# Composed pairs behind the scan: four staging buffers in place of two, and two or three copies for each weight chunk

## The chip, the cores and the metric

The kernel runs on the 8 cores of one Trainium2 chip. Each core computes one of the 8 sequences (4096 tokens of width 1024); the cores share no data. The metric is the device time of the slowest core, in microseconds (us), as the median of several runs.

## What is computed

```python
# x: (8, 4096, 1024), one sequence for each core
h = layernorm(ln(x))                      # two layer norms in a row
v, o = h @ Wv + bv, sigmoid(h @ Wo + bo)
attn = normalised gated causal scores @ v # a scan over the sequence
x  = ln(x) + o * attn
h2 = layernorm(x)
x  = x + square(leaky(h2 @ W1 + b1)) @ W2 + b2      # W1: 1024 x 3072, W2: 3072 x 1024
x1 = x_in + ln(x)
W1c = sum_k w_k A1[idx_k] @ B1[idx_k]     # 32 of 256 experts, rank 64: 1024 x 4096
W2c = sum_k w_k A2[idx_k] @ B2[idx_k]     # 4096 x 1024
out = x1 + ln(gelu(ln(x1) @ W1c) @ W2c)
```

`W1c` is the composed weight: a product with inner size 32 x 64 = 2048. It is written to the scratch tensor `w1c_scr` in memory and is read back much later.

## The kernel before

All instructions are written out by hand, engine by engine, and joined by semaphores. The work of a core falls in stages:

1. The scan over 32 tiles of 128 tokens (`for k in range(NT)` on each engine), up to about 500 us. TensorE makes v and o of each tile, and between them blocks of the composed weight `W1c`.
2. The stretch behind the scan, about 500 to 585 us: the rest of the composed blocks, and the load of the next weight, `w1a`.
3. The first feed-forward network, 8 groups of 4 tiles: `up(g)` (line 886) and four times `down(u)` (line 903), TensorE all the time.
4. The composition of `W2c` and the second network (lines 923 and 1052).

**Composed blocks.** `W1c` has 64 blocks of 128 x 512, numbered j. `compose(j)` (line 750) is 16 matmuls of TensorE into a PSUM bank; `evac(j)` on ScalarE (line 1745) copies the bank to half of a staging buffer `wst`, in bf16. Two blocks make a pair p = j // 2 of 256 KB. `store_pair(p)` (line 1738) sends a pair to `w1c_scr` from ScalarE's DMA queue. It is issued after the copy of the first block of the next pair. There are two staging buffers, `wst[p % 2]`; the first copy of pair p waits on `s_cst2[p % 2]` until the store of pair p - 2 has landed. As the copy waits, everything behind it on ScalarE waits.

45 of the blocks (`NLOOP`) lie in the scan. Blocks 45 to 63 come behind it. There the results go in turn to three banks (`psD` and the two halves of `psA`), so `compose(j)` waits until block j - 3 is copied (`s_cev`).

**The next weight.** `w1a` comes in 8 chunks c of 128 x 3072 float32 (1.5 MB), through two buffers `w1st`. For each chunk ScalarE writes the scaled bf16 weight `w1a_b` (line 1823, `s_w1s`), and VectorE adds to the sum `accw` (lines 1380 and 1383, `s_w1a`). SP loads chunk c (line 406) when both have dealt with chunk c - 2. Between the chunks SP also transposes the rows `h2row` to `h2T` (line 350) and loads `xa` (line 343). ScalarE's program here is a chunk, two copies of blocks, and for c = 2 to 5 one `h2row` (line 1801). What is left of the 19 copies comes behind the eighth chunk.

**The gate to the next stage.** `up(0)` waits for `s_cev` at 64 (all blocks copied) and `s_w1s` at 8 (all chunks scaled), and for the first four transposes. Behind its third block stands `b1_cols`, which needs `hib` and `lob`, VectorE's split of `accw` (lines 1387 and 1391). POOL loads the weight `w2a_b` for `down`: two parts once block 55 is made and chunk 6 is scaled (line 607), four parts once block 63 is made (line 611). SP waits for the last stores of `wst` before it loads `b2bc` over that buffer (lines 416 to 418).

The copies of blocks and the chunks interleave by this loop of ScalarE:

```python
for c in range(8):
    a.wait_ge(s_w1st[c % 2], 16 * (c // 2 + 1))
    a.activation(w1a_b[:, c * HA:(c + 1) * HA], w1st[c % 2], AF.Copy, scale=...).then_inc(s_w1s, 1)
    for _ in range(2):
        if j < 64:
            evac(j)
            j += 1
    if 2 <= c < 6:
        rows_of_h2(c - 2)
```

Of the kernel before, what the change touches and what calls it, by code (L numbers as in the profile page):

```python
# [7 lines left out]
BF16 = mybir.dt.bfloat16  # L8
U32 = mybir.dt.uint32
AF = mybir.ActivationFunctionType  # L10
# [53 lines left out]
def build_program():  # L64
# [5 lines left out]
    def dint(name, shape, dt=F32):  # L70
        return nc.dram_tensor(name, shape, dt).ap()

    sem = nc.alloc_semaphore
# [18 lines left out]
    w1c_d = dint("w1c_scr", [128, 8 * FF], BF16)  # L92
# [41 lines left out]
    def arena(name, cols, dt, kb):  # L134
        return nc.alloc_sbuf_tensor_at(name, [128, cols], dt, offset=24544 + int(kb * 1024))[:, :]
# [26 lines left out]
    tks = arena("tks", 64, F32, 80)  # L162
    osc = arena("osc", 128, F32, 80.25)
    idb = arena("idb", 128, BF16, 196)
    wst = [arena(f"wst{p}", 1024, BF16, 196 + 2 * p) for p in range(2)]
    hT3 = [t.rearrange("p (c t) -> p c t", c=8) for t in hT]


# [84 lines left out]
    def cbank(j):  # L253
        return psD if j < NLOOP else tailb[(j - NLOOP) % 3]
# [15 lines left out]
    s_xst = [sem(f"s_xst{p}") for p in range(XR)]  # L270
# [5 lines left out]
    s_num, s_acc, s_rd, s_gt, s_sm, s_S, s_xb = (  # L276
        sem(n) for n in ("s_num", "s_acc", "s_rd", "s_gt", "s_sm", "s_S", "s_xb"))
    s_cmm, s_cev = sem("s_cmm"), sem("s_cev")
    s_cst2 = [sem(f"s_cst2_{p}") for p in range(2)]
    s_w1st = [sem(f"s_w1st{p}") for p in range(2)]  # L280
    s_w1s, s_w1a, s_hilo, s_b1m, s_b1p = (sem(n) for n in ("s_w1s", "s_w1a", "s_hilo", "s_b1m", "s_b1p"))
    s_w2a = [sem(f"s_w2a{p}") for p in range(6)]
# [40 lines left out]
    with nc.Block() as block:  # L323
        @block.sync
        def _(e):
# [32 lines left out]
            def load_xo(u):  # L358
                if u >= 2:
                    e.wait_ge(s_x1, u - 1)  # L360
                e.dma_start(xo[u % 2], x_d[u * 128:(u + 1) * 128, :]).then_inc(s_xo[u % 2], 16)
# [8 lines left out]
            for s in LOADS:  # L370
# [12 lines left out]
                c = u % 8  # L383
# [29 lines left out]
            for u in range(2):  # L413
                load_xr(u)
                load_xo(u)
            for p in range(2):
                e.wait_ge(s_cst2[p], 16 * 16)
            e.dma_start(b2bc, b2a_d.partition_broadcast(128)).then_inc(s_b2, 16)
            for g in range(NG):
                if g >= 1:  # L420
# [1277 lines left out]
        def _(a):  # L1698
# [36 lines left out]

            def store_pair(p):
                a.wait_ge(s_cev, 2 * p + 2)
                a.dma_start(w1c_d[:, p * 1024:(p + 1) * 1024], wst[p % 2]).then_inc(s_cst2[p % 2], 16)

            def evac(j):  # L1740
                a.wait_ge(s_cmm, j + 1)
                p, h = j // 2, j % 2
                if p >= 2 and h == 0:
                    a.wait_ge(s_cst2[p % 2], 16 * (p // 2))
                a.activation(wst[p % 2][:, h * 512:(h + 1) * 512], cbank(j), AF.Copy).then_inc(s_cev, 1)  # L1745
                if p >= 1 and h == 0:
                    store_pair(p - 1)

# [19 lines left out]
            for k in range(NT):  # L1768
                j = COMP0[k]
                a.wait_ge(s_oe, k + 1)  # L1770
                a.activation(ob, ob, AF.Tanh, scale=f32(0.5)).then_inc(s_th, 1)
                if k % 4 == 0 and k:
                    gates4(k // 4, 1)
                if j < COMP0[k + 1]:
                    evac(j)
                    j += 1
                if k % 4 == 3 and k + 1 < NT:
                    gates3((k + 1) // 4)
                    gates4((k + 1) // 4, 0)
                if k == 0:  # L1780
                    rows_of_h(5)
                    scale_a(0)
                    scale_a(1)
                if k + AHEAD < NT:
                    rows_of_h(k + AHEAD)
                if 1 <= k <= 3:
                    for q in range(2 * k, 2 * k + 2):
                        scale_a(q)
                if j < COMP0[k + 1]:
                    evac(j)  # L1790
                if k % 4 == 2 and k + 2 < NT:
                    gates1((k + 2) // 4)

            def rows_of_h2(u):
                a.wait_ge(s_rs2, u + 1)
                if u >= 2:
                    a.wait_ge(s_h2T[u % 2], 16 * (u // 2))
                else:
                    a.wait_ge(s_hT[u], 16 * 6)
                m = mv2[u % 2]  # L1800
                a.activation(h2row[u % 2], xa[u % 3], AF.Identity, bias=m[:, 4:5], scale=m[:, 3:4]).then_inc(s_h2, 1)
# [17 lines left out]
            j = NLOOP  # L1819
            a.wait_ge(s_o, NT)  # L1820
            for c in range(8):
                a.wait_ge(s_w1st[c % 2], 16 * (c // 2 + 1))
                a.activation(w1a_b[:, c * HA:(c + 1) * HA], w1st[c % 2], AF.Copy,
                             scale=cst[:, C_G2 + c:C_G2 + c + 1]).then_inc(s_w1s, 1)
                for _ in range(2):
                    if j < 64:
                        evac(j)
                        j += 1
                if 2 <= c < 6:
                    rows_of_h2(c - 2)  # L1830
            while j < 64:
                evac(j)
                j += 1
            store_pair(31)
            a.wait_ge(s_b1p, 1)
            for g in range(NG):
# [176 lines left out]
```

## Time and profile before

| | us |
|---|---|
| median of 3 runs | 2250.64 |
| lowest and highest of them | 2246.59, 2254.3 |
| the profiled execution | 2246.71 |
| span of its slowest core (core 5), first to last instruction | 2245.2 |
| spans of its other cores | 2236.7 to 2243.2 |
| TensorE busy in that span | 2174.3 (97%) |
| ScalarE busy | 808.2 (36%) |
| VectorE busy | 1394.3 (62%) |

The traced execution is 1.5 us longer than its slowest core's span, and 3.9 us below the median of the three runs. Times in the rows are counted from the start of the core's span. A row of a timeline gives the start, the duration, the engine, the line, the operation, output<-input, the count, and in brackets the idle time before it and who ended it.

### The profile page before, as it was taken

To read this page: it belongs to the slowest core of one execution; us is meant where nothing else is said; L and a number is where in the kernel's file an instruction comes from. 1 tells how busy PE (TensorE), PEld (TensorE's weight loads), DVE (VectorE), ACT (ScalarE), POOL (GpSimd) and SP (SyncE) were. 2 spreads that over 40 slices of the span, in tenths; PEclk is the share of its full clock that TensorE was granted. 3 is DMA by queue.
4 is the path that set the end of the run, shared out by engine and by line. 5 is a ranking of instruction groups with operands and counts; after the bars stand their busy time and mean duration, and the time that the engine had idled before them with its cause. 6 is when DMAs were issued, how large, how long until landed. Compare 5 with 4: busy or idle time off the path is not lost.

```text
span 2245.2 us, 32349 instructions; the slowest of 8 cores (2236.7 to 2245.2 us)
## 1 busy us (share of the span) xinstructions
PE 2174.3 (97%) x10276; PEld 988.0 (44%) x10276; DVE 1394.3 (62%) x2197; ACT 808.2 (36%) x1091; POOL 357.0 (16%) x443
## 2 busy tenths in 40 slices
PE   7899999998899999999999999999999999999997
PEld 3344444443344444444444444444444444444443
DVE  4688666654466656656655755666566675555554
ACT  4644333324435435435436211144444441111111
POOL 1221112102132322322322421000000000000000
PEclk9999999999999999999999999999999999999999
DMA  9775556569953443543434888373744555444443
GB/s 244 211 190 143 130 134 146 120 161 275 215 145 105 142 135 100 141 138 98 141 111 171 193 189 197 94 190 85 168 109 100 160 156 192 169 181 174 170 172 110
DMA packets 234360, 348.29 MB, mean 155 GB/s; under 512 B 105297, under 2 KB 170833, under 8 KB 227537
## 3 DMA queue, kind: packets, MB, share of 16 engines
q1 hardware_dynamic: 212594, 272.80, 41.1%
q0 software_dynamic: 14688, 56.63, 13.2%
q10 hardware_dynamic: 6912, 16.78, 2.0%
q8 instruction: 87, 1.43, 0.3%
q14 instruction: 79, 0.65, 0.1%
HBM read 252.85 MB, written 109.05 MB: 161 GB/s over the span
## 4 chain that ended last, share of the span: by engine, by line
PE 89%; DMA 5%; DVE 2%; issue 1%; ACT 1%; POOL 1%; SPq 0%; DVEq 0%; ACTq 0%; POOLq 0%
PE psC L923 9%; PE psA L923 9%; PE psC L886 7%; PE psA L903 7%; PE psD L750 7%; PE psB L903 6%; PE psC L1052 6%; PE psA L1052 6%; PE psA L675 4%; PE psB L675 4%; PE psD L886 4%; PE psE L886 4%; PE psD L923 4%; PE psE L923 4%; DMA w1c_scr<-wst 3%; PE psE L1052 2%
## 5 line engine op out<-in xcount | busy, mean ns | idle before, releaser
L531 POOL TENSOR_TENSOR mva<-mva,powc 128x1 f32<-128x1 f32 x64 | 46.2, 721 | 986.5 <-DVE mva L1167 986.5
L750 PE MATMUL psD<-blk,resw 128*128 128x512 bf16 x832 | 188.0, 379 | 6.1 <-ACT wst L1745 3.8
L886 PE MATMUL psC<-h2T,w1a_b 128*128 128x512 bf16 x768 | 175.3, 382 | 7.0 <-ACT wst L1745 7.0
L1456 DVE SCALAR_TENSOR_TENSOR prel<-prel 128x512 f32<-128x512 f32 x192 | 134.0, 718 | 56.5 <-ACT prel L1850 55.9
L903 PE MATMUL psB<-w2a_b,mT 128*128 128x512 bf16 x768 | 168.4, 379 | 0.0
L903 PE MATMUL psA<-w2a_b,mT 128*128 128x512 bf16 x768 | 168.4, 379 | 0.0
L1930 ACT ACTIVATE pb<-pb,mva 128x1024 f32<-128x1024 f32 x32 | 39.7, 1241 | 261.5 <-POOL mva L533 261.5
L750 PEld LDWEIGHTS psD<-blk,resw 128*128 128x128 bf16 x832 | 81.0, 98 | 105.5 <-issue 8.4
L886 PEld LDWEIGHTS psC<-h2T,w1a_b 128*128 128x128 bf16 x768 | 75.5, 98 | 99.2 <-issue 11.3
L675 PE MATMUL psA<-wv_b,hT 128*128 128x512 bf16 x512 | 116.8, 381 | 0.0
L675 PE MATMUL psB<-wo_b,hT 128*128 128x512 bf16 x512 | 115.7, 379 | 0.0
L903 PEld LDWEIGHTS psB<-w2a_b,mT 128*128 128x128 bf16 x768 | 75.2, 98 | 90.6
L903 PEld LDWEIGHTS psA<-w2a_b,mT 128*128 128x128 bf16 x768 | 75.1, 98 | 90.7
L923 PE MATMUL psA<-xraw,w1p 128*128 128x512 bf16 x384 | 93.8, 379 | 4.2 <-DVE cu L1481 4.2
L886 PE MATMUL psD<-h2T,w1a_b 128*128 128x512 bf16 x384 | 90.7, 379 | 4.9 <-ACT prel L1850 4.9
L923 PE MATMUL psC<-xraw,w1p 128*128 128x512 bf16 x384 | 93.3, 379 | 0.0
L1855 ACT ACTIVATE mT<-prel 128x512 bf16<-128x512 f32 x96 | 60.2, 627 | 90.6 <-DVE prel L1456 90.6
L886 PE MATMUL psE<-h2T,w1a_b 128*128 128x512 bf16 x384 | 90.7, 379 | 0.0
L1220 DVE TENSOR_TENSOR ob<-psB,bop 128x1024 f32<-128x1024 f32 x32 | 39.1, 1223 | 82.3 <-PE psB L675 82.3
L525 POOL TENSOR_TENSOR mv<-mv,powc 128x2 f32<-128x2 f32 x32 | 45.0, 1408 | 273.3 <-DVE mv L1162 273.3
L1052 PE MATMUL psC<-w2g,gT 128*128 128x512 bf16 x384 | 87.3, 384 | 0.8 <-ACT pb L1880 0.8
L1806 ACT ACTIVATE yb<-yb,mvb 128x1024 f32<-128x1024 f32 x32 | 39.7, 1240 | 134.3 <-POOL mvb L533 134.3
(278 smaller groups left out, 3889.2 us busy)
## 6 DMA issues: line engine op xcount, KB each, us to landing
g_scr<-gst SPq DMA_DIRECT2D x64, 512.0 KB, 4.0
gT<-g_scr SPq DMA_DIRECT2D x16, 2048.0 KB, 7.4
xs<-x SPq DMA_DIRECT2D x32, 512.0 KB, 6.7
xb_scr<-xs SPq DMA_DIRECT2D x32, 512.0 KB, 5.8
xa<-xb_scr SPq DMA_DIRECT2D x32, 512.0 KB, 3.9
xr<-xb_scr SPq DMA_DIRECT2D x32, 512.0 KB, 4.7
xo<-x SPq DMA_DIRECT2D x32, 512.0 KB, 5.1
x_scr<-x SPq DMA_DIRECT2D x32, 512.0 KB, 5.9
```

The lines of the kernel that those rows point to most:

```text
L525: e.tensor_tensor(m[:, 4:6], m[:, 2:4], powc, op=ALU.pow).then_inc(*po.up())
L531: e.tensor_tensor(m[:, 3:4], m[:, 2:3], powc[:, 0:1], op=ALU.pow).then_inc(*po.up())
L675: mm = e.matmul(ps[:, n * 512:(n + 1) * 512], hT[t % 6][:, c * 128:(c + 1) * 128], w[:, c * 1024 + n * 512:c * 1024 + (n + 1) * 512], star ...
L750: mm = e.matmul(cbank(j), resw[:, (i // 4) * 8192 + q * 512 + (i % 4) * 128:(i // 4) * 8192 + q * 512 + (i % 4 + 1) * 128], blk[n % 2][:, ...
L886: mm = e.matmul(fcb[j % 4], w1a_b[:, c * HA + fb * 128:c * HA + (fb + 1) * 128], h2T[g % 2][:, c * 512:(c + 1) * 512], start=(c == 0), sto ...
L903: mm = e.matmul(psAB[u % 2][:, n * 512:(n + 1) * 512], mT[:, fb * 512 + i * 128:fb * 512 + (i + 1) * 128], w2a_b[:, fb * 1024 + n * 512:fb ...
L923: mm = e.matmul(bank[:, 0:n], lhs(i), rhs[:, i * n:(i + 1) * n], start=(first and i == 0), stop=(i == k - 1), skip_group_check=not first)
L1052: mm = e.matmul(bank, lhs(i), rhs(i), start=(first and i == 0), stop=(i == 15), skip_group_check=not first)
L1456: v.scalar_tensor_tensor(pr, pr, 0.01, pr, op0=ALU.mult, op1=ALU.max).then_inc(s_lk, 1)
L1806: a.activation(yb[u % 2], yb[u % 2], AF.Identity, bias=m[:, 4:5], scale=m[:, 3:4]).then_inc(s_yn, 1)
L1855: a.activation(mT[:, (fb - 1) * 512:fb * 512], prel[(i - 1) % 4], AF.Square).then_inc(s_sqa, 1)
L1930: a.activation(t, t, AF.Identity, bias=m[:, 4:5], scale=m[:, 3:4]).then_inc(s_yn5, 1)
```

## The change

Pairs 24 to 31 go through four staging buffers, `wst[p % 4]`; the two new ones lie where `xs5` (a tile buffer of the scan, used for the last time by tile 23) was. Pairs below 24 keep `p % 2`. Pairs 26 and 27 wait only until the last store from `xs5` has landed, pairs 28 to 31 for the store of pair p - 4. Pairs 24 and 25 wait, as before, for the stores of pairs 22 and 23. ScalarE copies 2, 2, 3, 2, 3, 2, 3 and 2 blocks behind the eight chunks, 19 in all, so that none is left behind the eighth.

```diff
-    wst = [arena(f"wst{p}", 1024, BF16, 196 + 2 * p) for p in range(2)]
+    wst = [arena(f"wst{p}", 1024, BF16, (196, 198, 132, 134)[p]) for p in range(4)]
...
-            for p in range(2):
-                e.wait_ge(s_cst2[p], 16 * 16)
+            for p in range(4):
+                e.wait_ge(s_cst2[p], 16 * (14, 14, 2, 2)[p])
             e.dma_start(b2bc, b2a_d.partition_broadcast(128)).then_inc(s_b2, 16)
...
             def store_pair(p):
                 a.wait_ge(s_cev, 2 * p + 2)
-                a.dma_start(w1c_d[:, p * 1024:(p + 1) * 1024], wst[p % 2]).then_inc(s_cst2[p % 2], 16)
+                b = p % 2 if p < 24 else p % 4
+                a.dma_start(w1c_d[:, p * 1024:(p + 1) * 1024], wst[b]).then_inc(s_cst2[b], 16)
 
             def evac(j):
                 a.wait_ge(s_cmm, j + 1)
                 p, h = j // 2, j % 2
-                if p >= 2 and h == 0:
-                    a.wait_ge(s_cst2[p % 2], 16 * (p // 2))
-                a.activation(wst[p % 2][:, h * 512:(h + 1) * 512], cbank(j), AF.Copy).then_inc(s_cev, 1)
+                b = p % 2 if p < 24 else p % 4
+                if 2 <= p < 26 and h == 0:
+                    a.wait_ge(s_cst2[b], 16 * (p // 2))
+                if p in (26, 27) and h == 0:
+                    a.wait_ge(s_xst[5], 16 * 3)
+                if p in (28, 29) and h == 0:
+                    a.wait_ge(s_cst2[b], 16 * 13)
+                if p in (30, 31) and h == 0:
+                    a.wait_ge(s_cst2[b], 16)
+                a.activation(wst[b][:, h * 512:(h + 1) * 512], cbank(j), AF.Copy).then_inc(s_cev, 1)
                 if p >= 1 and h == 0:
                     store_pair(p - 1)
...
-                for _ in range(2):
+                for _ in range((2, 2, 3, 2, 3, 2, 3, 2)[c]):
                     if j < 64:
                         evac(j)
                         j += 1
```

In the order of the instructions only ScalarE's rows move. The first place is ScalarE from the third to the fifth chunk (`w1st` to `w1a_b`); `wst_154` and `wst_155` are the two old staging buffers, `wst_156` and `wst_157` the new ones, and the lines 1745, 1738, 1801 and 1823 of before are 1753, 1739, 1809 and 1831 now. Before:

```order
L1823 ACTIVATE w1a_b<-w1st_156,cst_sb 128x3072
L1745 ACTIVATE wst_154<-psA 128x512
L1745 ACTIVATE wst_155<-psA 128x512
L1738 DMA w1c_scr<-wst_154 128x1024
L1801 ACTIVATE h2row_169<-xa_166,mva_93 128x1024
L1823 ACTIVATE w1a_b<-w1st_157,cst_sb 128x3072
L1745 ACTIVATE wst_155<-psD 128x512
L1745 ACTIVATE wst_154<-psA 128x512
L1738 DMA w1c_scr<-wst_155 128x1024
L1801 ACTIVATE h2row_170<-xa_167,mva_94 128x1024
L1823 ACTIVATE w1a_b<-w1st_156,cst_sb 128x3072
```

With the change:

```order
L1831 ACTIVATE w1a_b<-w1st_158,cst_sb 128x3072
L1753 ACTIVATE wst_154<-psA 128x512
L1753 ACTIVATE wst_155<-psA 128x512
L1739 DMA w1c_scr<-wst_154 128x1024
L1753 ACTIVATE wst_155<-psD 128x512
L1809 ACTIVATE h2row_171<-xa_168,mva_93 128x1024
L1831 ACTIVATE w1a_b<-w1st_159,cst_sb 128x3072
L1753 ACTIVATE wst_156<-psA 128x512
L1739 DMA w1c_scr<-wst_155 128x1024
L1753 ACTIVATE wst_156<-psA 128x512
L1809 ACTIVATE h2row_172<-xa_169,mva_94 128x1024
L1831 ACTIVATE w1a_b<-w1st_158,cst_sb 128x3072
```

Block 51 stands one chunk earlier, and blocks 52 and 53 (pair 26) go to a buffer of their own.

The second place is ScalarE from the eighth chunk to the first row of `up(0)`. Before:

```order
L1823 ACTIVATE w1a_b<-w1st_157,cst_sb 128x3072
L1745 ACTIVATE wst_155<-psA 128x512
L1745 ACTIVATE wst_154<-psD 128x512
L1738 DMA w1c_scr<-wst_155 128x1024
L1745 ACTIVATE wst_154<-psA 128x512
L1745 ACTIVATE wst_155<-psA 128x512
L1738 DMA w1c_scr<-wst_154 128x1024
L1745 ACTIVATE wst_155<-psD 128x512
L1738 DMA w1c_scr<-wst_155 128x1024
L1850 ACTIVATE prel_171<-psC,b1p 128x512
```

With the change:

```order
L1831 ACTIVATE w1a_b<-w1st_159,cst_sb 128x3072
L1753 ACTIVATE wst_157<-psA 128x512
L1739 DMA w1c_scr<-wst_156 128x1024
L1753 ACTIVATE wst_157<-psD 128x512
L1739 DMA w1c_scr<-wst_157 128x1024
L1858 ACTIVATE prel_173<-psC,b1p 128x512
```

Two copies stand behind the eighth chunk, where there were five.

## Rows read from the trace of the kernel before

**Rows 1.** The page's head and its first part: span, engines, busy time.
```profile
span 2245.2 us, 32349 instructions; the slowest of 8 cores (2236.7 to 2245.2 us)
PE 2174.3 (97%) x10276; PEld 988.0 (44%) x10276; DVE 1394.3 (62%) x2197; ACT 808.2 (36%) x1091; POOL 357.0 (16%) x443
```

**Rows 2.** The chain that ended last, 480 to 620 us: start, duration, what.
```profile
486.39 3.45 PE psD L750 x16
...
516.33 13.42 DMA w1c_scr<-wst
```

**Rows 3.** Who waited for whom, 497 to 590 us: total, times, longest.
```profile
ACT wst L1745 <- DMA w1c_scr<-wst: 40.9, 8, 9.7
...
PE psA L750 <- ACT wst L1745: 8.4, 5, 4.7
PE psC L886 <- ACT wst L1745: 7.0, 1, 7.0
...
PE psD L750 <- ACT wst L1745: 3.8, 4, 1.5
```

**Rows 4.** Timeline of ScalarE, core 5.
```profile
516.26 0.60 ACT L1745 ACTIVATE wst<-psD 128x512 bf16<-128x512 f32 x1 [2.68 <-DMA w1c_scr<-wst]
...
529.83 0.60 ACT L1745 ACTIVATE wst<-psA 128x512 bf16<-128x512 f32 x1 [9.73 <-DMA w1c_scr<-wst]
...
531.54 2.84 ACT L1823 ACTIVATE w1a_b<-w1st,cst_sb 128x3072 bf16<-128x3072 f32 x1
...
583.67 0.60 ACT L1745 ACTIVATE wst<-psA 128x512 bf16<-128x512 f32 x1 [8.74 <-DMA w1c_scr<-wst]
...
584.17 0.60 ACT L1745 ACTIVATE wst<-psD 128x512 bf16<-128x512 f32 x1
```

**Rows 5.** Timeline of TensorE, core 5.
```profile
530.58 5.30 PE L750 MATMUL psA<-blk,resw 128*128 128x512 bf16 x16 [4.71 <-ACT wst L1745]
535.71 3.62 PE L750 MATMUL psD<-blk,resw 128*128 128x512 bf16 x16
...
574.58 3.61 PE L750 MATMUL psD<-blk,resw 128*128 128x512 bf16 x16 [0.65 <-ACT wst L1745]
585.24 5.37 PE L886 MATMUL psC<-h2T,w1a_b 128*128 128x512 bf16 x16 [7.04 <-ACT wst L1745]
...
595.10 3.62 PE L886 MATMUL psC<-h2T,w1a_b 128*128 128x512 bf16 x16
```

**Rows 6.** Timeline of VectorE: chunks 5, 6 and 7 of `w1a` as they land.
```profile
549.38 3.42 DVE L1383 SCALAR_TENSOR_TENSOR accw<-w1st,cst_sb,accw 128x3072 f32<-128x3072 f32 x1 [2.87 <-DMA w1st<-w1a]
557.95 3.42 DVE L1383 SCALAR_TENSOR_TENSOR accw<-w1st,cst_sb,accw 128x3072 f32<-128x3072 f32 x1 [5.15 <-DMA w1st<-w1a]
564.89 3.42 DVE L1383 SCALAR_TENSOR_TENSOR accw<-w1st,cst_sb,accw 128x3072 f32<-128x3072 f32 x1 [3.52 <-DMA w1st<-w1a]
```

**Rows 7.** Timeline of SP's queue: the issues of the loads of chunks 6 and 7.
```profile
546.03 0.36 SPq L406 DMA_DIRECT2D w1st<-w1a  x1
...
554.18 0.50 SPq L406 DMA_DIRECT2D w1st<-w1a  x1
```

**Rows 8.** DMA queues, 495 to 610 us (ScalarE's: packets, MB, share), and stores to landing.
```profile
q10 hardware_dynamic: 1584, 2.88, 6.9%
...
w1c_scr<-wst ACTq DMA_DIRECT2D x11, 256.0 KB, 9.4
```

**Rows 9.** Busy time by stretch; behind the engines the clock, DMA share, GB/s.
```profile
530.00:545.00 15.00, 12.37 (x48) 4.95 (x48) 5.42 (x6) 9.90 (x8) 0.81 (x2) 0.89 1.05 231
```

**Rows 10.** The weight of `down`: last issues on POOL, landing, and first use.
```profile
578.74 2.97 POOL L611 DMA_DIRECT2D w2a_b<-w2a  x4 [13.69 <-PE psD L750]
...
DMA to landing us min/median/max: 18.4/30.0/37.8
...
629.63 10.52 PE L903 MATMUL psA<-w2a_b,mT 128*128 128x512 bf16 x48
```

**Rows 11.** Timeline of TensorE on core 0, the second longest.
```profile
535.50 3.62 PE L750 MATMUL psD<-blk,resw 128*128 128x512 bf16 x16
...
583.37 6.54 PE L886 MATMUL psC<-h2T,w1a_b 128*128 128x512 bf16 x16 [6.50 <-ACT wst L1745]
```

More of the change, by code:

```diff
@@ L278, in build_program @@
     s_cmm, s_cev = sem("s_cmm"), sem("s_cev")
-    s_cst2 = [sem(f"s_cst2_{p}") for p in range(2)]
+    s_cst2 = [sem(f"s_cst2_{p}") for p in range(4)]
     s_w1st = [sem(f"s_w1st{p}") for p in range(2)]
```

## The prediction

> **What bounds the kernel now.** I read the page's head first: TensorE is busy for 97% of the span [rows 1], so a change can only pay where TensorE stands still, or by making it run at its higher clock. The waits behind the scan, from 497 to 590 us, then say where it stands still: 8.4 us before blocks in `psA`, 3.8 us before blocks in `psD`, and 7.0 us before the first matmul of `up(0)`, all on ScalarE's copies to `wst`; and ScalarE's copies in turn waited 40.9 us, in 8 waits, on stores of `wst` [rows 3]. The chain of waits shows why: between two steps of TensorE at its own pace (16 matmuls, one block, in 3.45 us) stands one store after another, the longest 13.42 us [rows 2]. With two staging buffers a pair waits for the store of the pair before the last, and since a store is issued only with the next pair's first copy, there is really one store in the air at a time. From pair 24's first copy at 516.26 to pair 31's at 583.67 [rows 4] that makes 67.4 us for 7 pairs, 9.6 us each, where TensorE needs 6.9 us for a pair.
>
> The timeline of ScalarE shows what that holds up: the copy of block 50 (pair 25) comes at 529.83 after 9.73 us of waiting for pair 23's store; the copy of block 62 (pair 31) comes at 583.67 after 8.74 us, block 63's follows at 584.17 [rows 4]. TensorE stops twice for longer. It resumes with block 53 at 530.58 after 4.71 us, and its last block, 63, starts at 574.58, so it is made at 578.2; `up(0)` starts at 585.24, 1.07 us behind block 63's copy, after 7.04 us of idling [rows 4, 5]. Between the two stops it loses the rest, 8.4 + 3.8 - 4.7 = 7.5 us in eight short stops [rows 3].
>
> **What stays.** Pairs 24 and 25 still wait for the stores of pairs 22 and 23. So the 13.42 us store and the 9.73 us wait before block 50 stand as they are [rows 2, 4], and so does TensorE's restart at 530.58. Its first block takes 5.30 us there, at a granted clock that averages 0.89 over 530 to 545 (of the two levels, part of it at 1.2 GHz) [rows 5, 9]. Nothing of the change acts before this point. Nothing is taken away either: the same 19 copies, 8 chunks, 11 stores.
>
> **Blocks 53 to 63.** From block 54 at 535.71 [rows 5] there are 10 blocks. With three banks, block j needs block j - 3 copied. Following ScalarE's new order by hand: block 51 is copied right behind 50, block 52 behind chunk 3 at 535, block 53 as it is made (536), blocks 54, 55, 56 behind chunk 4 as they are made, the last at 546.4. None of these copies waits for a store: pair 26 and 27 take `xs5`, free since tile 23's store. Pair 28 (block 56, 546) needs pair 24's store, issued at 530.4; pair 29 (block 58, 553) needs that of pair 25, issued at 535; pairs 30 and 31 have stores issued at about 541 and 547. Each has 16 to 20 us, and the longest in the trace took 13.42 us. So the 40.9 us of waiting on stores shrink to the two that stand, and TensorE runs its 10 blocks on end: 535.71 + 10 x 3.45 = 570.2, where it was 578.2.
>
> **The gate.** Block 63's copy follows at 570.4 and `up(0)` 1.07 us later, at 571.5. That is 585.24 - 571.5 = **13.7 us** earlier, if the chunks of `w1a` allow it.
>
> **The clock.** The first block of `up(0)` took 5.37 us after the stop of 7.04 us, against 3.62 us for the same 16 matmuls at 595.10 [rows 5]. A short stop costs nothing after it: the block behind 0.65 us of idling took 3.61 us [rows 5]. Now only about 1.2 us lies ahead of `up(0)`, so these **1.75 us** go too. Sum 15.5 us. Core 0, where the restart takes longer, gives the same: 535.50 + 34.5 + 1.3 = 571.3 against 583.37, 12.1 us, and 6.54 - 3.62 = 2.9 us, together 15.0 [rows 5, 11].
>
> **The chunks of the next weight.** This is the cover that has to hold. Chunk 5 is loaded when chunk 3 is scaled, and this was at 531.54 + 2.84 = 534.4 [rows 4]; one more copy (0.5 us) now stands ahead of it: 534.9. Chunk 5 landed at 549.38 [rows 6], a load of 15.0 us. Chunk 7 is loaded when ScalarE and VectorE (3.42 us) have dealt with chunk 5: it was issued at 554.18 and landed at 564.89, 10.7 us [rows 6, 7]. With the sum S of the two loads, chunk 7 lands at 534.9 + 3.4 + S = 538.3 + S, which is 564.0 by the trace's S = 25.7. Chunk 6, issued at 546.03 before [rows 7], goes out at about 541.5. It need not disturb: chunk 7 followed it by 6.9 us [rows 6], and 549.9 + 2 x 6.9 = 563.7. Behind chunk 7 stand its scaling (2.84) and two copies (0.6 until the second can start), so block 63's copy is held only if chunk 7 lands after 570.4 - 3.4 = 567.0, S over 28.7. The slack is 3 us.
>
> What eats the slack: transfers move forward. By 564 us two more stores (pairs 28 and 29) are on their way. The queue of the stores held 6.9% of the engines for 115 us with 11 stores [rows 8], 0.72 us of all engines each: 1.4 us. POOL's first two parts of `w2a_b` start when chunk 6 is scaled, some 3.5 us earlier, and may take half the engines: 1.7 us. Sum 3.1 us against 3.0. I take 0.3 us for it, a little over the 0.1 of the difference, as the two estimates are rough. Below, it is nothing; above, see the rivals. VectorE's `hib` and `lob` for `b1_cols` are ready some 8.9 us after chunk 7 lands, at 573 to 576, and `b1_cols` comes 5.2 us into `up(0)`, at 576.7: they cost nothing, and would cost about what chunk 7 is late beyond that.
>
> **Behind it.** TensorE has no other idle time worth naming in the first network, so the gain stays whole if nothing else becomes late. Next in line is `w2a_b` for `down`. Its last four parts are issued when block 63 is made; from 578.74 + 2.97 the slowest landed within 37.8 us, by 619, and `down(0)` began at 629.63 [rows 10]. Now they are issued 8.0 us earlier (by 611) and needed 15.2 us earlier (614.4): 3 us are left, and most parts are needed later than that. Nothing. On SP the wait for the last stores now covers four semaphores and ends some 13 us earlier too; only `b2bc` and group 1's transposes are queued behind it.
>
> **Sum.** 13.7 + 1.75 - 0.3 = 15.2 us. The profiled execution, 2246.71 us, would be 2231.5. The median shown lies 3.9 us above it; from 2250.64 the forecast is **2235.4 us**.
>
> **Rivals.**
>
> *A. The transfers bound the stretch.* The DMA engines are full here: a share of 1.05 from 530 to 545 us [rows 9]. More stores in flight take time from the chunks. If each of the two loads is stretched by the whole 3.1 us, and one store more (0.72 us) lies in front of each, S is 25.7 + 6.2 + 1.4 = 33.3: chunk 7 lands at 571.6, `up(0)` starts 3.4 + 1.1 us later at 576.1, and the gain is 9.1 + 1.75 = 10.9 us: 2239.7 us. For it: the full engines. Against it: what has to move before chunk 7 lands is nearly the same work as before. The Trainium skill (DMA: Bandwidth & Descriptors, Issuing engines are not separate DMA queues) says that DMAs issued from SP, ACT and POOL run on the same 16 engines and interleave, so that more of them buy no bandwidth; by that rule alone, A would be the likelier case; the full share of the row agrees with it, yet what is bought here is not bandwidth but the end of a wait for a landing.
>
> *B. The same chain, taken further, is no gain or a loss.* ScalarE scales a chunk only behind its copies, a load waits for that scaling, and now up to three copies stand there, with TensorE's blocks ahead of each. If loads stretch under this, the stretch is set by them and not by TensorE: the gain falls under 0.3% (6.75 us, about what a measurement of this kernel can tell from none) from S = 37.4, is nothing from S = 44.2 (22 us a load), and the kernel is slower by over 0.3% from S = 51, loads of over 25 us. At 26 us a load `up(0)` starts at 594.8, 7.8 us later than now by the clock's 1.75: 2258 us. For it: chunk 5 took 15.0 us as it is. Against it: both loads would have to take half as long again as chunk 5's, with the same bytes to move.
>
> *C. More than forecast.* Pair 23's store lands earlier than after 13.42 us, as it depends on what flies beside it. Without the stop before block 53, 4.71 + 1.7 us more: 2229 us.
>
> *D. The change does not do what it says,* because a wait remains: pair 28 or 29 still late on a store. That needs a store of over 16 us; at 20 us pair 28 is 4 us late and the gain about 11 us. I count it with A.
>
> **How the numbers follow.** Forecast 0.73. A (with D) 0.14, C 0.03, B 0.10, of which 0.03 is a loss of more than 0.3%. So faster is 0.88 (A lies on this side, less 0.02 for its end), same 0.09 (the rest of B and that end), slower 0.03. The range reaches from C, 2229, to 2242, past A by the 3 us that the runs before scatter; beyond lie B and little else.
>
> **What would show it.** In the profile after: the copies of `wst` wait on stores for some 12 us behind the scan and no longer 41, with the wait before block 50 still there; TensorE's blocks from 54 on follow at 3.45 us; `up(0)` starts within 2 us of block 63's end, some 14 us earlier, and its first 16 matmuls take about 3.6 us; chunk 7 lands at 564 to 567; no wait before `down(0)`. Wrong would be: chunk 7 behind 568 with ScalarE waiting for `w1st` (A, B); a wait for a store at pair 28 or 29 (D); a new idle time of TensorE before `b1_cols` or `down(0)`.

## The result, and the profile after

The changed kernel took 2241.57 us (median of 11 runs) against 2246.59 us for the kernel before (median of 11), 5.0 us less. The ratio is 0.9971, 95% interval 0.996 to 0.9982: a gain of 6.5 us, interval 4 to 9 us, where 15.2 us were forecast. One run of the changed kernel, 2351.47 us with the cores of one die at a lower clock, is left out of the ratio. Run once more on another chip the changed kernel gave 0.9953 (0.9935 to 0.9972), 10.7 us. So the change is faster, but the first measurement falls just short of the 0.3% that the prediction took as its bar, and the second is past it.

The median lies in the stated range of 2229 to 2242 us by 0.4 us, and that is luck. The forecast was counted down from the median of three runs, 2250.64 us, and the eleven runs put the kernel before some 4 us lower; from 2250.64 us the gain of 6.5 us would give 2244.1 us, outside the range. Only about half of the forecast gain is there.

The page's head after; it answers to [rows 1]:

```profile
span 2239.5 us, 32351 instructions; the slowest of 8 cores (2223.8 to 2239.5 us)
PE 2174.2 (97%) x10276; PEld 988.1 (44%) x10276; DVE 1394.7 (62%) x2197; ACT 807.9 (36%) x1091; POOL 356.9 (16%) x443
```

Core 5 is again the slowest, 5.7 us shorter than before. The waits from 497 to 590 us answer to [rows 3]:

```profile
DVE accw L1383 <- DMA w1st<-w1a: 23.1, 7, 5.7
ACT w1a_b L1831 <- DMA w1st<-w1a: 13.9, 5, 4.5
ACT wst L1753 <- DMA w1c_scr<-wst: 12.5, 2, 9.4
```

The copies' waits on stores fell from 40.9 us in eight to 12.5 us in two; the two are pairs 24 and 25, as they had to be. TensorE's timeline on core 5 answers to [rows 5], with the brackets telling who ended each stop:

```profile
529.99 5.75 PE L750 MATMUL psA<-blk,resw 128*128 128x512 bf16 x16 [4.53 <-ACT wst L1753]
535.58 3.62 PE L750 MATMUL psD<-blk,resw 128*128 128x512 bf16 x16
539.03 3.62 PE L750 MATMUL psA<-blk,resw 128*128 128x512 bf16 x16
543.31 3.61 PE L750 MATMUL psA<-blk,resw 128*128 128x512 bf16 x16 [0.67 <-DMA blk<-b1t,idxu]
...
567.48 3.62 PE L750 MATMUL psD<-blk,resw 128*128 128x512 bf16 x16
573.69 3.61 PE L886 MATMUL psC<-h2T,w1a_b 128*128 128x512 bf16 x16 [2.60 <-DMA h2T<-h2row]
...
612.71 1.89 PE L886 MATMUL psC<-h2T,w1a_b 128*128 128x512 bf16 x8 [1.39 <-ACT prel L1858]
...
620.65 9.22 PE L903 MATMUL psA<-w2a_b,mT 128*128 128x512 bf16 x42 [1.31 <-DVE mT L1461]
...
660.79 3.62 PE L886 MATMUL psC<-h2T,w1a_b 128*128 128x512 bf16 x16
```

The reader is to see four stops that the kernel before did not have: block 56 for its gather, `up(0)` for a transpose, and two in group 0. On core 0 the gather costs more, and the clock is lower behind it (5.29 us for a block of 16 matmuls, at a granted clock of 0.76 on the mean from 533 to 540 us):

```profile
533.24 5.29 PE L750 MATMUL psA<-blk,resw 128*128 128x512 bf16 x16 [2.96 <-DMA blk<-b1t,idxu]
```

One core is too little here, as each of these stops falls differently on each. So I took three starts from every core's timeline: block 45, `up(0)` (first block of group 0) and `up(1)`. Means over the 8 cores, in us; the last three columns are TensorE's idle time from block 47 on by what ended it. The stop for `wst` directly ahead of `up(0)` is not in the column for `wst`: it was 7.0 us on the mean before, and 0.9 and 0.6 us in the two executions of the changed kernel.

| | block 45 to up(0) | group 0 | both | up(1) to end | for wst | for blk | for h2T |
|---|---|---|---|---|---|---|---|
| before | 84.3 | 86.5 | 170.8 | 1574.2 | 9.3 | 0.0 | 0.0 |
| changed | 75.4 | 86.6 | 162.0 | 1574.1 | 2.7 | 2.6 | 1.1 |
| changed, again | 75.3 | 87.4 | 162.7 | 1575.4 | 2.8 | 2.2 | 2.0 |

Each row is one execution. The two of the changed kernel differ by 0.1 and 0.8 us in the two stages, so a difference of 1 us tells little here.

So the mean core gains 8.8 us between block 45 and `up(1)` and nothing behind it. The slowest of eight cores, which is the metric, shows a bit less or more of it by chance: core 5 was 10.3 us ahead at `up(1)` (671.07 before, 660.79 now) and 5.7 us at the end. Of the other 4.6 us, 2.9 went in a stage that the change doesn't touch, where VectorE sums the second composed weight:

```profile
1779.93 1.62 PE L923 MATMUL psA<-xraw,w1p 128*128 128x512 bf16 x4 [2.60 <-DVE cu L1481]
...
1808.19 1.02 PE L923 MATMUL psA<-xraw,w1p 128*128 128x512 bf16 x4 [2.24 <-DVE cu L1481]
...
1834.80 1.87 PE L923 MATMUL psA<-xraw,w1p 128*128 128x512 bf16 x4 [2.28 <-DVE cu L1481]
```

These three waits are 7.1 us here; on the eight cores of the same execution they are 2.6 to 7.3 us. Before they were 4.2 us on core 5 and 2.9 to 6.5 us on the eight. With means of 1574.2 and 1574.1 us for all that follows `up(1)`, I take them for scatter and no effect.

### The profile page after: what moved, and what is told of

Its sections match the earlier page's. It is cut to its first block, busy times and chain, and to the rows that moved or that the text cites. A ratio compares the mean times of both kernels' runs of the same rounds, so it can differ in the third digit from the quotient of the medians.

```text
span 2239.5 us, 32351 instructions; the slowest of 8 cores (2223.8 to 2239.5 us)
## 1 busy us (share of the span) xinstructions
PE 2174.2 (97%) x10276; PEld 988.1 (44%) x10276; DVE 1394.7 (62%) x2197; ACT 807.9 (36%) x1091; POOL 356.9 (16%) x443
## 4 chain that ended last, share of the span: by engine, by line
PE 88%; DMA 6%; DVE 2%; issue 2%; ACT 1%; POOL 1%; SPq 0%; DVEq 0%; ACTq 0%; POOLq 0%
PE psC L923 9%; PE psA L923 9%; PE psD L750 7%; PE psA L903 7%; PE psC L886 7%; PE psB L903 6%; PE psC L1052 6%; PE psA L1052 6%; PE psA L675 4%; PE psB L675 4%; PE psD L923 3%; PE psE L923 3%; PE psD L886 3%; PE psE L886 3%; PE psE L1052 2%; PE psD L1052 2%
## 5 line engine op out<-in xcount | busy, mean ns | idle before, releaser
L1052 PE MATMUL psC<-w2g,gT 128*128 128x512 bf16 x384 | 86.5, 382 | 0.8 <-ACT pb L1888 0.8
```

The source lines that it names most:

```text
L1052: mm = e.matmul(bank, lhs(i), rhs(i), start=(first and i == 0), stop=(i == 15), skip_group_check=not first)
```

## The experiments

The theory after the result: behind the scan the 16 DMA engines are full until `w2a` has landed. The stores' latency was the bound only as long as one store was in the air at a time; without it, whatever else is due lands late: the gathers of `blk`, the transposes, and in group 0 the transposes again. The queues from 495 to 610 us (packets, MB, share of the 16 engines) and some transfers (KB each, median us to landing), first the changed kernel:

```profile
q1 hardware_dynamic: 7893, 19.23, 57.6%
q0 software_dynamic: 2864, 6.64, 37.1%
q10 hardware_dynamic: 1584, 2.88, 8.4%
...
w1st<-w1a SPq DMA_DIRECT2D x7, 1536.0 KB, 11.8
w2a_b<-w2a POOLq DMA_DIRECT2D x6, 1024.0 KB, 37.4
...
h2T<-h2row SPq DMA_TRANSPOSE x6, 15.9
```

and the kernel before:

```profile
q1 hardware_dynamic: 6929, 18.90, 53.6%
q0 software_dynamic: 3179, 7.31, 41.4%
...
w1st<-w1a SPq DMA_DIRECT2D x7, 1536.0 KB, 10.5
w2a_b<-w2a POOLq DMA_DIRECT2D x6, 1024.0 KB, 26.5
...
h2T<-h2row SPq DMA_TRANSPOSE x5, 8.4
```

Both sum to over 100%, with about the same bytes (28.85 MB in the changed kernel, 29.18 MB before). A share near 1 says that the engines had packets in hand, not how much they moved: on core 5 the changed kernel moved 334 GB/s at a share of 1.10 from 545 to 560 us, and 179 GB/s at 1.08 from 590 to 610 us. In the changed kernel the transposes land in 15.9 us and not 8.4, as medians of six and of five; the four that `up(0)` needs took 12.5, 14.7, 10.8 and 17.1 us, against 11.3, 8.4, 7.7 and 5.7 before.

With the gathers it is only in part that they land late. The last of the four that block 56 waits for is issued 25.1 us behind the start of block 45 in both kernels. On core 5 it landed at 43.9 us before, where block 56 started at 47.1 us; in the changed kernel block 56 starts as it lands, at 45.6 us. It came 1.7 us later, and it is needed sooner. The rival was that each stop has its own cause and can be taken away by itself.

**Buffers only** (four buffers, two copies for each chunk).

```diff
-                for _ in range((2, 2, 3, 2, 3, 2, 3, 2)[c]):
+                for _ in range(2):
```

> Four staging buffers, but two copies for each chunk as before, so three blocks are left behind the eighth chunk. In the changed kernel's profile the time from block 45 to up(0), as a mean over the 8 cores, is 75.4 us (84.3 before). Theory (stores were the bound up to block 56, now gathers, transposes and chunks are): here blocks 62 and 63 wait for copies that stand behind chunk 7, so up(0) comes some 4 to 5 us later than in the changed kernel: 79 to 80 us, and 0.9985 to 0.999 of before. Rival (the number of copies is of no account, the buffers are all): 75 to 76 us.

Measured: block 45 to `up(0)` 80.0 us, ratio 0.9977 (0.9961 to 0.9993). The theory's value. Half of the stretch's gain is the buffers', and the other half needs the copies to be out of the way of the last chunks.

**Copies only** (two buffers, 19 copies spread over the chunks).

```diff
-                for _ in range(2):
+                for _ in range((2, 2, 3, 2, 3, 2, 3, 2)[c]):
```

> Two staging buffers, with 2, 2, 3, 2, 3, 2, 3, 2 copies for the chunks. Theory: with two buffers one store is in the air at a time and sets the pace, so block 45 to up(0) stays at 83 to 85 us and the time within 0.1% of before. Rival (the chunks' waits in ScalarE's order were the bound): 78 to 80 us and 0.2% faster.

Measured: 83.8 us, as the theory has it, but group 0 88.5 and the ratio 1.004 (1.0011 to 1.0068): slower, not the same. On the mean the stretch is no longer than before; group 0 is 2.0 us longer, and what follows `up(1)` 3.2 us, which is within the scatter of single executions (1573.2 to 1578.1 us over all the kernels here). The stretch is long on cores 0 and 1 alone, 88.2 and 90.1 us. The waits of core 1, 497 to 590 us:

```profile
ACT wst L1745 <- DMA w1c_scr<-wst: 41.1, 7, 12.0
DVE accw L1383 <- DMA w1st<-w1a: 33.4, 5, 11.8
```

On that core the second wait was 19.1 us before. I read it so that a third copy that waits for a store holds the next chunk's scaling, and so its load, back; no run takes this apart. That is what the change would have been without its buffers.

**New buffers first** (pairs 24 and 25 take the new ones, so that they don't wait for the stores of 22 and 23).

```diff
-                b = p % 2 if p < 24 else p % 4
+                b = p % 2 if p < 24 else (p + 2) % 4
```

with the waits to match. 

> As the changed kernel, but pairs 24 and 25 take the two new buffers, so no pair behind the scan waits for the stores of 22 and 23. ScalarE's wait of 9.45 us before block 50 goes, and with it TensorE's stop before block 53 (4.5 us and a slow block). Theory (the gathers of the last eight blocks land at about 543 us and hold block 56 anyway): block 45 to up(0) 73 to 75 us, only 1 to 2 us less than the changed kernel, and TensorE now waits 4 to 8 us for blk. Rival (that stop is the bound, nothing is behind it): 67 to 69 us, 6 to 8 us less and 0.3% faster than the changed kernel.

Measured: 74.9 us, ratio 0.996 (0.9937 to 0.9982). TensorE's stop for `wst` went from 2.7 to 0.1 us, that for `blk` from 2.6 to 5.7 us. On core 5:

```profile
PE psA L750 <- DMA blk<-b1t,idxu: 6.8, 1, 6.8
```

One wait in place of the other, as the theory says. So the stop before block 53, which I had called the floor of the stretch, was not the only one.

**Late stores** (the eight stores of pairs 24 to 31 behind block 63).

```diff
-                if p >= 1 and h == 0:
+                if 1 <= p < 25 and h == 0:
                     store_pair(p - 1)
...
-            store_pair(31)
+            a.wait_ge(s_cev, 64)
+            for p in range(24, 32):
+                store_pair(p)
```

> The changed kernel with the stores of pairs 24 to 31 issued behind block 63's copy and no waits for them before (eight stores of the right size; those of pairs 24 to 27 send the contents of later pairs, so that part of the composed weight is wrong). It takes 6 stores out of the stretch and puts them beside group 0. Theory (transfers bind: stores in the air delay gathers, transposes and chunks): chunk 7 lands 2 us or more earlier, the waits for blk and h2T shrink, block 45 to up(0) 72 to 74 us, but up(0) to up(1) grows from 86.6 us. Rival (stores cost the others nothing): 75 to 76 us and no other change.

Measured: block 45 to `up(0)` 72.2 us, 3.2 less than the changed kernel, and group 0 99.5 us, 12.9 more; ratio 1.0003 (0.9985 to 1.0022). The waits of core 1, 560 to 680 us:

```profile
ACT h2row L1805 <- DMA h2T<-h2row: 16.8, 1, 16.8
...
PE psC L886 <- ACT prel L1856: 12.9, 1, 12.9
```

ScalarE waits 16.8 us for one transpose before it may write the next row, the copies of PSUM behind it wait too, and then TensorE. But the transpose is late first of all by the program: SP waits for the last stores, which land late when eight are issued together, before it loads `b2bc`, and group 1's transposes stand behind that load. SP's waits on core 1, 555 to 625 us:

```profile
SPq L417 <- DMA w1c_scr<-wst: 33.2, 4, 26.6
```

It was 13.9 us in the changed kernel. So the first of these transposes goes out 102.7 us behind block 45's start on core 5, and not 92.9. Once issued it landed in 15.9 to 20.5 us on the eight cores, against 17.9 to 20.2: no slower. What speaks for the theory in this run is the stretch ahead of it, where `blk` fell from 2.6 to 0.8 us and `h2T` from 1.1 to 0.0; the 12.9 us of group 0 do not. The changed kernel shows the same wait of ScalarE smaller (core 5, 596 to 680 us):

```profile
ACT h2row L1809 <- DMA h2T<-h2row: 6.4, 2, 5.3
```

and there TensorE's stop behind ScalarE's copy `prel` is 1.39 us, where it is 12.9 us here.

**Rows late** (group 0's last two rows behind ScalarE's 24 copies). The condition of the rows gains `and (g or fb < 15)`, and behind the loop stands:

```diff
+                if g == 0:
+                    rows_of_h2(6)
+                    rows_of_h2(7)
```

> The changed kernel, but in group 0 ScalarE makes the rows of tiles 6 and 7 behind the copies of the 24 blocks and not between them, so a late transpose can't hold the copies of PSUM. Theory (the second half of the missing gain is group 0: rows wait for the transposes that the full DMA engines make late, 86.6 us from up(0) to up(1) where TensorE's own work is some 85): up(0) to up(1) 84.9 to 85.3 us on all cores, everything else as in the changed kernel, so 1 to 2 us less. Rival (group 0's extra time is something else): no difference.

Measured: group 0 87.0 us, ratio 0.9974 (0.9955 to 0.9992). The theory's number missed: taking the rows out of the copies' way is no help by itself. Two other waits took their place. From the waits of core 7, 585 to 700 us, TensorE's alone and then (585 to 680 us) all engines':

```profile
PE psA L903 <- DVE mT L1461: 3.5, 1, 3.5
...
DVE st L1150 <- DMA xa<-xb_scr: 5.8, 1, 5.8
```

VectorE's statistics wait 5.8 us (2.4 to 5.8 us on the eight cores) for the load of `xa` that stands behind the transposes on SP, and TensorE waits 1.2 to 3.5 us for `mT` before `down(0)` on seven of them.

The wait for `mT` has a part that no DMA queue explains, and the changed kernel has it too. VectorE and POOL on its core 5:

```profile
617.62 2.88 DVE L1461 TENSOR_TENSOR mT<-prel 128x512 bf16<-128x512 f32 x1
617.62 5.10 POOL L567 TENSOR_TENSOR xr<-xr,b2bc 128x1024 f32<-128x1024 f32 x2
```

At other times this instruction of VectorE takes 0.69 us. Where it starts together with POOL's addition of `b2bc` to `xr`, it takes 2.88 or 2.89 us, on every core of both kernels. Before, the addition began 1.0 to 4.0 us ahead of `down(0)`, and only core 3 stopped for `mT` (0.56 us). In the changed kernel it begins 0.3 to 0.9 us ahead, and all eight cores stop, for 0.6 to 1.3 us. The 2.2 us that the instruction takes longer are more than any of these stops. The addition comes later probably because VectorE's last statistics do: ScalarE's rows waited 4.8 us on the mean for transposes, and 1.2 us before.

**Gathers early** (new buffers first, and the last four gathers issued when block 47 is made).

```diff
-            for j in range(max(NLOOP, 48), 52):
-                gather_after(j)
+            e.wait_ge(s_cmm, 48)
+            for i in range(4):
+                gather_b(7, i)
```

> Pairs 24 and 25 in the new buffers (as in the run before), and POOL issues the four gathers of the last eight blocks together when block 47 is made, not one behind each of blocks 48 to 51 (about 4, 8, 11 and 14 us earlier). Theory (one pool of DMA engines serves all): the waits for blk go or shrink to 2 us, but the chunks of w1a and the transposes get later, so block 45 to up(0) 70 to 73 us and group 0 no shorter than 87 us; block 45 to up(1) 158 to 161 us against 162. Rival (the gathers are bound by when they are issued, the engines have room): block 45 to up(0) 67 to 68 us and group 0 unchanged at 86.6.

Measured: 75.8 us, group 0 87.5, both 163.3; ratio 0.997 (0.9948 to 0.9992). Worse than the theory's 158 to 161, and far from the rival's 67. `blk` fell from 5.7 to 4.1 us only, and `wst` and `h2T` came back with 1.4 us each. The last gather went out 7 to 10 us earlier than in the run with the new buffers first, and took 26.2 to 29.0 us to land where it had taken 18.1 to 20.1 us (cores 4 to 7). It landed 43 to 44 us behind block 45's start, where it had landed at 43 to 45 us. This is the plainest sign that the engines, and not the time of issue, set the landing.

**w2a late** (all six parts behind block 63).

```diff
-            e.wait_ge(s_cmm, 56)
+            e.wait_ge(s_cmm, 64)
             for q in (4, 5):
```

> The changed kernel with the first two parts of w2a issued with the other four, when block 63 is made (some 10 us later). Theory (the transposes ahead of up(0) are late because w2a's first parts are on the engines with them): no core waits for h2T at up(0), block 45 to up(0) 74 to 75 us; but w2a lands later, and group 0 with down(0) pays it back: up(0) to up(1) 87 to 90 us. Rival (w2a and the transposes don't meet): h2T waits of 2 to 6 us on one or two cores stay.

Measured: `h2T` 0.0 on all cores, block 45 to `up(0)` 74.1 us, group 0 89.8 us, both 163.9; ratio 0.996 (0.9925 to 0.9995). As the theory says: the wait for the transpose goes and is paid back, by stops for `w2a` of 2.0 us on the mean. On core 0, 560 to 700 us:

```profile
PE psA L903 <- DMA w2a_b<-w2a: 4.0, 1, 4.0
```

**Rows late and gathers early together.** 

> e5 and e6 together. Theory: what the early gathers win is kept since group 0 no longer waits: block 45 to up(1) 156 to 159 us and 0.5% faster than before. Rival (engines full, the wait only moves, to w2a or to the transposes ahead of up(1)): 160 to 162 us, no better than the changed kernel.

Measured: both stages 161.4 us, ratio 0.9969 (0.9952 to 0.9987). The rival's case: no better than the changed kernel.

**Half chunks** (chunks 2 to 7 of `w1a` by half).

```diff
-                e.dma_start(w1st[c % 2], w1a_d[c * 128:(c + 1) * 128, :]).then_inc(...)
+                e.dma_start(w1st[c % 2][:, 0:HA // 2], w1a_d[c * 128:(c + 1) * 128, 0:HA // 2]).then_inc(...)
```

> The changed kernel with chunks 2 to 7 of w1a loaded by half (1536 of 3072 columns, 0.75 MB and not 1.5 MB; the other half of the buffers keeps the chunk before, so the weight is wrong). All instructions and waits stay, 4.7 MB of transfers go. Theory (the full DMA engines are the bound behind the scan): pair 23's store, the gathers and the transposes all land sooner, the waits for blk, wst and h2T fall from 2.6 + 2.7 + 1.1 us to under 2 us together, block 45 to up(0) 67 to 70 us and not 75.4, group 0 85 to 86 us. Rival (each transfer has a fixed latency, or TensorE is the bound by then): 73 to 75 us.

Measured: 69.4 us, `wst` 0.1, `blk` 1.6, `h2T` 0.0 us; both stages 155.7; ratio 0.9941 (0.9925 to 0.9957). With 4.7 MB fewer and no other edit, pair 23's store no longer stops TensorE and the gathers land sooner, though neither was touched: the store landed in 2.0 to 7.0 us (six cores) and not 10.6 to 14.4 (seven cores of the changed kernel), the last gather in 11.4 to 15.1 us (four cores) and not 17.2 to 21.3 (three). This is what tells full engines from fixed latencies. Group 0 stayed at 86.3 us: its stops are those of the changed kernel, 0.7 us for `prel` and 1.2 us for `mT` on the mean, and none is for `w2a`.

**xr late** (four loads of 0.5 MB moved from before `up(0)` to behind the transposes of tiles 4 and 5).

```diff
-            for u in range(2):
-                load_xr(u)
-                load_xo(u)
...
                     if u + 3 < NT:
                         load_xa(u + 3)
+                    if u == 5:
+                        for v in range(2):
+                            load_xr(v)
+                            load_xo(v)
```

> The changed kernel with SP's four loads of xr and xo for tiles 0 and 1 (2 MB, needed only behind down(0)) moved from before up(0) to behind the transposes of tiles 4 and 5. Theory (full engines; group 0's rows wait for transposes): group 0 falls from 86.6 to 85 to 86 us, the rest stays; less than 0.1% in all, since w2a still fills the engines. Rival (w2a alone fills them): no difference in group 0.

Measured: group 0 84.8 us on the mean, 84.1 on four of the cores, against 86.6 and 87.4; block 45 to `up(0)` 73.6; ratio 0.9965 (0.9952 to 0.9978). Here is the gain that the rows could not give. The 1.8 us in the stretch ahead are scatter in the main: TensorE's stop before block 53 is shorter by 1.1 us on the mean, ahead of the moved loads. Those of group 0 have two sources. Group 1's second transpose landed in 14.1 to 18.6 us and not 18.5 to 26.1, and the stops for `prel` fell from 0.6 to 0.2 us on the mean. The stops for `mT` fell by more, from 1.1 to 0.2 us: POOL's addition needs `xr`, so it now begins 0.6 to 3.4 us behind the start of `down(0)` on seven cores, and none of these stops. On core 1 it still begins ahead of `down(0)`, together with the instruction that writes `mT`, and the stop is there:

```profile
607.21 5.09 POOL L568 TENSOR_TENSOR xr<-xr,b2bc 128x1024 f32<-128x1024 f32 x2
607.22 2.88 DVE L1462 TENSOR_TENSOR mT<-prel 128x512 bf16<-128x512 f32 x1
610.25 2.10 PE L904 MATMUL psA<-w2a_b,mT 128*128 128x512 bf16 x9 [1.31 <-DVE mT L1462]
```

So by the traces the larger part of the gain is that POOL's addition moved out of VectorE's way, and the smaller that less stood in front of the transposes. No run moves the addition alone.

**The change again, and new buffers first together with the later loads of xr.** 

> The changed kernel once more, beside the next one on the same chip. Theory (full engines, a gain of about 9 us on the mean core, of which the slowest of eight shows 6 to 9): 0.996 to 0.9975 of before; block 45 to up(0) 75 to 76 us, group 0 86 to 87 us, TensorE waiting 2 to 3 us each for blk and for wst. Rival (the first profile was a lucky or unlucky one): block 45 to up(0) 72 or 78 us.

> Pairs 24 and 25 in the new buffers and the four loads of xr and xo behind the transposes of tiles 4 and 5, together. Theory: group 0 at 84.8 to 85.5 us as with the later loads alone, block 45 to up(0) 73 to 75 us, since new_first trades the stop for pair 23's store against the wait for blk; 0.1 to 0.2% faster than the changed kernel on the same chip (0.995 to 0.996 of before). Rival (the two gains add up, 1 us each): block 45 to up(0) under 73 us.

Measured on one chip: the changed kernel 0.9953 (0.9935 to 0.9972) with 75.3 and 87.4 us, the combination 0.9939 (0.9914 to 0.9964) with 75.3 and 85.1 us, `blk` 6.1, `wst` 0.1. The changed kernel came out faster than the 0.996 to 0.9975 expected, with the stages as expected but for group 0's 0.4 us more; the combination missed its 73 to 75 us for the stretch by 0.3, and the rival's 73 by more. The sum of the stages is 2.3 us less, while the times (2244.06 and 2240.9 us) are not told apart by their intervals. This is the best of the kernels here that compute the whole result, by a margin that was not settled: `xr` late by itself was not run on that chip (0.9965 on another).

## Why the forecast was half right

1. **What bounds the kernel: right.** The stores' serial chain set the stretch, and it went: `wst` waits of 12.5 us were forecast as some 12, pairs 28 and 29 did not wait (rival D is out), block 54 started at 535.58 and block 63 at 567.48, so that at 3.45 us a block it was made at 570.9 and not at 570.2; 0.67 us of that is core 5's wait for `blk` at 543.31.
2. **The gate: a leg left out.** `up(0)` was put at 571.5 on the condition of the chunks alone. Chunk 7 landed at 566.44 by VectorE's row, within the 564 to 567 of the forecast, and held nothing:

```profile
566.44 3.42 DVE L1383 SCALAR_TENSOR_TENSOR accw<-w1st,cst_sb,accw 128x3072 f32<-128x3072 f32 x1 [4.62 <-DMA w1st<-w1a]
```

   But the gate has a third leg, the transposes, which the code names and the sum left out. Core 5 waited 2.6 us for one where 1.2 us were foreseen, and `up(0)` came at 573.69: 2.2 us late, 1.5 of them here and the rest from step 1. Core 1 waited 6.5 us and lost the clock as well (6.34 us for its first 16 matmuls).
3. **"TensorE runs its 10 blocks on end": a size off.** Mean idling for `blk` was 2.6 us, with single stops of 3.0 to 4.4 us on five cores. The gathers were in no step of the forecast.
4. **The clock's 1.75 us: right in itself** (`up(0)`'s first 16 matmuls took 3.61 us on core 5), and given back within group 0 by the stops of 1.39 us for `prel` and 1.31 us for `mT`. Group 0 took 87.1 us on core 5 (85.8 before), and 86.6 on the mean (86.5). "TensorE has no other idle time worth naming in the first network, so the gain stays whole" is the step that failed: next in line were the transposes that share the engines with `w2a`, by way of ScalarE's rows, and `mT` beside POOL's addition. The sum for `w2a` was off too: its last part took 50.9 us to land and not 37.8, and came at 624.7 on core 5, 6.8 us behind the start of `down(0)`, where 3 us to spare were forecast. It stopped TensorE on core 4 alone, for 0.8 us, because the parts are needed one after the other.
5. **The slack sum was of the right kind and aimed at the wrong transfers.** The loads of chunks 5 and 7 took 16.8 and 11.5 us on core 5, S = 28.3, where the rows gave 25.7 and the sum for what moved forward 3.1 more. But I let the moved transfers weigh on the chunks only. SP's queue shows where they fell as well (core 5, changed kernel: start, duration of the issue):

```profile
537.64 5.95 SPq L350 DMA_TRANSPOSE h2T<-h2row  x1
543.74 3.25 SPq L343 DMA_DIRECT2D xa<-xb_scr  x1
547.14 1.50 SPq L406 DMA_DIRECT2D w1st<-w1a  x1
```

   Chunk 6's load was to go out at 541.5; the issues ahead of it took 9.2 us, and it went at 547.14.
6. **Rival A had most of the cause.** It gave 10.9 us of gain with full engines, and the two measurements are 6.5 and 10.7 us. Its path by way of chunk 7 was not what happened. The Trainium skill (DMA: Bandwidth & Descriptors, Issuing engines are not separate DMA queues) says that DMAs issued by ScalarE, SP and GpSimd run on the same 16 engines and interleave. The trace agrees: the shares of the three queues sum to 103%, and in the run with early gathers the landing did not move with the issue. Rival A was weighed and given 0.14; with a share over 1 in the very rows of the stretch it deserved more. C came near on cores 0 and 7 of the first profile, where the stop before block 53 was 1.3 and 0.8 us and the stretch 73.2 and 72.8 us, and not on the slowest.

Against the sum for the mean core, block 45 to `up(1)` moved 8.8 us where the forecast has 15.2: gathers 2.6, transposes at the gate 1.1 and stops in group 0 of 1.8 us (1.1 of them for `mT`, 0.6 for `prel`, where all stops were 0.1 before) make up 5.5 of the 6.4 us. The clock did give back what was forecast and a little more: the first 16 matmuls of `up(0)` took 5.9 us on the mean core before and 4.0 after. And the mean core had less to win than the one that the sum was taken from: its stops for `wst` from block 47 to `up(0)` were 16.3 us before, those of core 5 18.4. It is the profile's accounting and not an exact sum.

## What to carry to other kernels

When a wait for one transfer is removed in a stretch whose DMA shares already sum to 100%, list every transfer that the next gate and the next stage wait for, and move each back by what was moved forward; the one with the least slack is the next bound. Before adding buffers, look for transfers that nobody needs yet: moving 2 MB of them was worth as much as any reordering tried here. Then look whether the moved load also moved an engine's work: here the gain came for the larger part from POOL's addition, which waits for that load and had slowed an instruction of VectorE from 0.69 to 2.88 us. Where the metric is the slowest of eight cores, measure the stage on all eight: the mean core showed 8.8 and 8.1 us in two executions, both against the one profile of before, where the spans of the cores of one execution differed by 15.7 us.

## What the runs showed of the hardware

- The issue of a DMA is not free of the engines' load. SP's transposes took 1.22 us to issue at best, 5.95 us at 537.64 and 10.78 us at 599.00 in the changed kernel (core 5), with the queue's other DMAs behind them. The second transpose took 5.6 to 8.5 us to issue on the eight cores there, and 3.2 to 7.0 us with the chunks by half.
- A transpose landed in 3.1 to 25.9 us (median 12.5) on core 5 of the changed kernel from 490 to 700 us, and in 3.1 to 15.4 us (median 6.7) before. Six parts of `w2a` took 37.4 us at the median and up to 50.9 us, against 26.5 at the median and up to 37.8 in the kernel before.
- Stores of 0.25 MB landed in 2.0 to 13.4 us on core 5 of the two kernels, by what flew beside them; when eight were issued together behind block 63 they took 10.8 to 27.2 us, 20.7 at the median (core 7).
- An instruction of VectorE over 128x512 float32 that takes 0.69 us took 2.88 us where it started together with an addition of POOL over 128x1024 float32 (core 5 of the changed kernel at 617.62, and in both kernels on all cores).
